# Three buffers of gathered rows, and GpSimd's and VectorE's tiles written out, in a recommendation tower

### Which function is being tuned?

```python
e = jnp.stack([tbl_0[ids[:, 0]], ..., tbl_25[ids[:, 25]]], axis=1)      # 1024 x 26 x 32
x1 = jnp.einsum('bik,bjk,hij->bhk', e, e, W1) + b1[None, :, None]       # H = 128
x2 = jnp.einsum('bik,bjk,hij->bhk', x1, e, W2) + b2[None, :, None]      # H = 128
z = jnp.sum(jnp.concatenate([x1, x2], axis=1), axis=-1)                 # 1024 x 256
h = jnp.maximum(jnp.concatenate([z, dense_ctx], axis=1) @ W_top1 + b_top1, 0.0)
h = jnp.maximum(h @ W_top2 + b_top2, 0.0)
y = h @ W_top3                                                          # 1024 x 1
```

### What does the change do?

`E` gets a third buffer. GpSimd's and VectorE's loops over pairs of tiles become straight code for the eight tiles. The gathers read `ids_all` directly, so `ids_now`, its copies, the two extra rows of `ids_all` and their memset go. GpSimd now waits once for the load of the later ids, and, before the gathers of a chunk of tile t (t of 3 or more), for VectorE's transpose of the same chunk of tile t-3. There is a semaphore of arrivals for each chunk and each of the three buffers.

```diff
--- before.py
+++ after.py
@@ -119,6 +119,7 @@
 
 
 HOT = 6
+E_TILES = 3
 HOT_ROWS = 125
 HOT_CHUNKS = 8
 HOT_STEPS = HOT * HOT_CHUNKS
@@ -200,7 +201,7 @@
         CS = [CS_EVEN, CS_ODD]
         C1S = [c[:, C1_AT:CSLOTS, :].rearrange("p l (h b) -> p (l h) b", h=2) for c in CS]
         W2T = sb("W2T", [128, F, H])
-        E = sb("E", [128, 2, F - HOT, K])
+        E = sb("E", [128, E_TILES, F - HOT, K])
         X_HOT = sb("X_HOT", [128, HOT, B // Q])
 
         flat_p = P0[0:HOT_ROWS].rearrange("p i c -> p (i c)")
@@ -216,8 +217,7 @@
         crossed = nc.dram_tensor("crossed", (N_CROSS, TILE), F32, kind="Internal").ap()
         W1s = sb("W1s", [128, MW])
         ident = sb("ident", [128, 128])
-        ids_all = sb("ids_all", [128, NT + 2, F], I32)
-        ids_now = sb("ids_now", [128, 2, F], I32)
+        ids_all = sb("ids_all", [128, NT, F], I32)
         cols = sb("cols", [128, 10])
         kb = sb("kb", [128, 2])
         gap = sb("gap", [128, F // 2])
@@ -268,10 +268,8 @@
         top_loaded = sem("top_loaded")
         ident_zero = sem("ident_zero")
         ident_ready = sem("ident_ready")
-        ids_staged = sem("ids_staged")
-        gathers_begun = sem("gathers_begun")
-
-        gathered = [[sem(f"gathered_{c}_{s}") for c in range(len(CHUNKS))] for s in ("even", "odd")]
+
+        gathered = [[sem(f"gathered_{c}_{e}") for c in range(len(CHUNKS))] for e in range(E_TILES)]
         zeroed = sem("zeroed")
         w1_step = sem("w1_step")
         pre_psum = sem("pre_psum")
@@ -412,30 +410,21 @@
                                     pattern=[[-1, 128]], channel_multiplier=1).then_inc(ident_ready, 1)
             pool.wait_ge(ids_first, 16)
 
-            def tile(n, s, begin):
-
-                if not begin:
-
-                    pool.wait_ge(ids_staged, 2 * (n - 1) + s + 1)
-
-                pool.sem_inc(gathers_begun, 1)
-                for f, c in ((f, c) for c in range(len(CHUNKS)) for f in gathered_fields(c)):
-                    i = ids_all[:, s, f:f + 1] if begin else ids_now[:, s, f:f + 1]
-                    nc.gpsimd.indirect_dma_start(
-                        out=E[:, s, f - HOT, :], out_offset=None, in_=tables[f],
-                        in_offset=bass.IndirectOffsetOnAxis(ap=i.bitcast(U32), axis=0),
-                    ).then_inc(gathered[s][c], 16)
-
-            for s in range(2):
-                tile(0, s, True)
-            with pool.Fori(1, NPAIR) as n:
-                for s in range(2):
-                    tile(n, s, False)
+            for t in range(NT):
+                if t == 2:
+                    pool.wait_ge(ids_loaded, 16)
+                for c in range(len(CHUNKS)):
+                    if t >= E_TILES:
+                        pool.wait_ge(xt_ready, X_STEPS * (t - E_TILES) + c + 2)
+                    for f in gathered_fields(c):
+                        nc.gpsimd.indirect_dma_start(
+                            out=E[:, t % E_TILES, f - HOT, :], out_offset=None, in_=tables[f],
+                            in_offset=bass.IndirectOffsetOnAxis(ap=ids_all[:, t, f:f + 1].bitcast(U32), axis=0),
+                        ).then_inc(gathered[t % E_TILES][c], 16)
 
         @block.vector
         def _(dve):
             nc.vector.memset(zero[:], 0.0).then_inc(zero_set, 1)
-            nc.vector.memset(ids_all[:, NT:NT + 2, :], 0).then_inc(zeroed, 1)
             dve.wait_ge(hot_loaded, 16)
 
             def one_hot(lo, hi):
@@ -474,7 +463,7 @@
                     nc.vector.memset(BD[s][K * q:K * q + K, :, q % 2, F], 1.0).then_inc(zeroed, 1)
             dve.wait_ge(hot_used, HOT_STEPS)
             nc.vector.memset(P[0][:, :, A:PCOLS:PCOLS - 1 - A], 1.0).then_inc(zeroed, 1)
-            dve.wait_ge(zeroed, 2 + 2 * Q)
+            dve.wait_ge(zeroed, 1 + 2 * Q)
             dve.wait_ge(hot_out, len(HOT_LAST))
 
             def fold():
@@ -529,8 +518,6 @@
                                 t, t, m_view(y * MW + at(u, w), (step_i(u), v - u), (1, n)), ALU.add)
                 last.then_inc(tc_step, 1)
 
-            dve.wait_ge(ids_loaded, 16)
-
             def tile(n, s, begin):
                 t = 2 * n + s
 
@@ -539,8 +526,8 @@
                     u, v = CHUNKS[c]
                     fields = gathered_fields(c)
                     lo = fields.start
-                    dve.wait_ge(gathered[s][c], 16 * len(fields) * (n + 1))
-                    nc.vector.transpose(XT[s][:, :, lo:v].rearrange("p i f -> p f i"), E[:, s, lo - HOT:v - HOT]
+                    dve.wait_ge(gathered[t % E_TILES][c], 16 * len(fields) * (t // E_TILES + 1))
+                    nc.vector.transpose(XT[s][:, :, lo:v].rearrange("p i f -> p f i"), E[:, t % E_TILES, lo - HOT:v - HOT]
                                         ).then_inc(xt_ready, 1)
                     dve.wait_ge(xt_ready, X_STEPS * t + c + 2)
                     if c == 0 and not begin:
@@ -581,18 +568,13 @@
                 layout(len(CHUNKS) - 1).then_inc(bd_ready, 1)
                 products(A, F).then_inc(p_ready, 1)
 
-                nc.vector.tensor_copy(ids_now[:, s, :],
-                                      ids_all[:, bass.ds(t + 2, 1), :].rearrange("p o f -> p (o f)")
-                                      ).then_inc(ids_staged, 1)
-
             tile(0, 0, True)
             fold()
             dve.wait_ge(tc_step, 2)
             nc.vector.memset(P[1][:, :, A:PCOLS:PCOLS - 1 - A], 1.0).then_inc(zeroed, 1)
             tile(0, 1, True)
-            with dve.Fori(1, NPAIR) as n:
-                for s in range(2):
-                    tile(n, s, False)
+            for t in range(2, NT):
+                tile(t // 2, t % 2, False)
 
         @block.scalar
         def _(act):
```

### Where does the old version spend its time?

The page is one execution under the profiler, slowest core; times in us unless marked ns, Lnnn a source line. Parts: engine busy times, 40 slices in busy tenths (PEclk is TensorE's granted clock), DMA queues, the critical chain, the costliest instruction groups (busy, mean ns, idle before and its releaser), DMA issues.

```text
span 265.0 us, 10541 instructions
## 1 busy us (share of the span) xinstructions
PE 229.0 (86%) x4472; PEld 187.4 (71%) x4472; DVE 180.6 (68%) x732; ACT 141.9 (54%) x319; POOL 162.7 (61%) x166
## 2 busy tenths in 40 slices
PE   0899999987038599999999899939997999999796
PEld 0334444456038589999999899939997999898695
DVE  2999996999999999969392959185929193910000
ACT  8745726988215257655575385416554763138613
POOL 4777777747777067777777777777877776000000
PEclk9999999999859869999999999986999999999999
DMA  5994010003222041310440333143104412502310
GB/s 143 292 317 147 15 15 12 12 12 78 37 66 48 5 85 26 103 17 15 95 111 13 60 73 85 31 82 102 15 15 101 102 17 56 130 0 47 82 52 1
DMA packets 36635, 18.00 MB, mean 68 GB/s; under 512 B 22353, under 2 KB 34639, under 8 KB 36592
## 3 DMA queue, kind: packets, MB, share of 16 engines
q1 hardware_dynamic: 31472, 14.72, 21.2%
q0 software_dynamic: 5120, 2.63, 6.3%
HBM read 12.81 MB, written 4.53 MB: 65 GB/s over the span
## 4 chain that ended last, share of the span: by engine, by line
PE 31%; POOL 29%; DVE 17%; issue 16%; ACT 4%; DMA 2%; SPq 0%; POOLq 0%; DVEq 0%
POOL E L424 29%; PE pZ L820 8%; PE pC L753 4%; DVE BD L550 3%; PE pX L769 3%; PE pZ L769 3%; ACT CS_ODD L651 2%; PE pC L811 2%; PE pX L824 2%; DVE P L567 2%; DVE arena L567 2%; PE pY L769 2%; DVE BD L554 2%; PE pC L791 2%; PE pY L875 2%
## 5 line engine op out<-in xcount | busy, mean ns | idle before, releaser
L424 POOL DMA_INDIRECT E<-in_tbl,ids_now x120 | 120.4, 1003 | 46.9 <-issue 36.0
L651 ACT COPY CS_ODD<-pC 128x432 f32<-128x432 f32 (+1 forms) x48 | 37.8, 918 | 27.5 <-PE pC L791 13.9
L424 POOL DMA_INDIRECT E<-in_tbl,ids_all x40 | 41.7, 1042 | 13.9 <-issue 11.9
L651 ACT COPY CS_EVEN<-pC 128x432 f32<-128x432 f32 (+1 forms) x48 | 38.5, 931 | 19.7 <-PE pC L811 14.7
L451 DVE TENSOR_SCALAR P<-CS_EVEN,row_no 125x1024 f32<-125x1024 int16 x48 | 32.4, 746 | 0.2 <-issue 0.2
L567 DVE TENSOR_TENSOR P<-XT 128x32 f32<-128x32 f32 (+6 forms) x104 | 32.4, 385 | 0.1
L567 DVE TENSOR_TENSOR arena<-arena 128x32 f32<-128x32 f32 (+6 forms) x104 | 32.2, 383 | 0.1
L820 PE MATMUL pZ<-CS_EVEN,arena 128*128 128x128 f32 x208 | 27.2, 284 | 0.0
L820 PE MATMUL pZ<-CS_ODD,arena 128*128 128x128 f32 x208 | 26.3, 279 | 0.0
L820 PEld LDWEIGHTS pZ<-CS_EVEN,arena 128*128 128x128 f32 x208 | 24.9, 195 | 0.6
L753 PE MATMUL pC<-W1s,W2T 128*128 128x508 f32 x52 | 25.1, 611 | 0.0
(11 more groups left out here) (94 smaller groups left out, 351.9 us busy)
## 6 DMA issues: line engine op xcount, KB each, us to landing
arena<-packed SPq DMA_DIRECT2D x8, 384.0 KB
E<-in_tbl,ids_now POOLq DMA_INDIRECT x120, 2.4
packed<-CS_EVEN SPq DMA_DIRECT2D x8, 196.0 KB
packed<-CS_ODD SPq DMA_DIRECT2D x8, 196.0 KB
CS_EVEN<-in_hot_ids SPq DMA_DIRECT2D x6, 256.0 KB, 5.1
W2T<-in_cw SPq DMA_DIRECT2D x4, 256.0 KB, 5.3
A<-in_w_top SPq DMA_DIRECT2D x2, 512.0 KB
CS_EVEN<-in_tbl SPq DMA_DIRECT2D x6, 112.0 KB
```

Source lines behind the costliest of these rows:

```text
L424: nc.gpsimd.indirect_dma_start(out=E[:, s, f - HOT, :], out_offset=None, in_=tables[f], in_offset=bass.IndirectOffsetOnAxis(ap=i.bitcast(U ...
L651: nc.scalar.copy(by_sample[:, j % 2, SPAN * (j // 2):SPAN * (j // 2 + 1)], c_bank(u)[:, 0:2 * SPAN * n_l].rearrange("p (i q l) -> p i q l" ...
```

### How long did it take before?

| | |
|---|---|
| median of 3 runs | 268.58 us (267.5 to 268.91) |
| profiled execution, its time | 266.8 us |
| its span | 265.0 us |
| TensorE (PE) busy | 229.0 us, 86% |
| VectorE (DVE) busy | 180.6 us, 68% |
| GpSimd (POOL) busy | 162.7 us, 61% |
| ScalarE (ACT) busy | 141.9 us, 54% |
| chain that ended last | PE 31%, POOL 29%, DVE 17%, issue 16% |
| granted TensorE clock, mean | 0.955 |
| granted clock from 170 to 180 us, and PE busy in it | 0.81, 5.80 of 10 us |
| granted clock from 180 to 190 us, and PE busy in it | 0.84, 10.00 of 10 us |
| 160 gathers (line 424), busy | 162.1 us in all |

### What was expected?

The prediction took GpSimd's gathers to pace the kernel from about 94 us to 203 us, with TensorE the next limit. TensorE's 6.5 us of idle time and 3 us of clock gave a 9.5 us gain; forecast 259.3 us, 256.5 to 264 us.

### What happened to the run time?

New time over old: 0.9624, so faster.

The changed kernel takes 258.33 us (median of 5 runs, 258.13 to 259.43), against 268.42 us for the kernel before (5 runs, 267.5 to 268.91). The ratio is 0.9624, with a 95% interval of 0.959 to 0.9658. The forecast was 259.3 us, with a range of 256.5 to 264 us.

The account below looks back on a forecast made before the run.

Parts of the forecast that it names:

- Two waits, 10.9 us, both before tile 3's gathers, are removed; gathers end about 11 us earlier.: GpSimd's two waits for copied ids, 10.9 us together, go; gathers of tiles 3 to 7 end about 11 us earlier.
- TensorE is the next limit; it gets back 6.5 us of idle time and 3 us of clock.: TensorE after 94 us: regains idle 0.7, 4.2 and 1.6 us before tiles 4 to 6, plus 3 us of lower clock.
- the sum of 9.5 us: TensorE's expected gain after 94 us: 6.5 us of idle time and 3 us of lower clock.
- what the gathers allow: Tile 6's start as set by gathers ending 11 us earlier: 191.5 us.
- what TensorE allows: Tile 6's start as set from TensorE's side: 193 us.
- From tile 6 on TensorE sets the end alone, 62.5 us.: From tile 6's start, 202.45 us before the change, to the end: TensorE alone is the limit, for 62.5 us.
- The first 94 us stay as they are.: Start of the kernel, where VectorE's fold holds TensorE up: no change expected in the first 94 us.
- The way to a slower kernel, code fetched late or a longer issue,: Written-out GpSimd and VectorE programs fetched late, or 0.3 us more issue per gather: about 290 us; chance of slower 0.03.
- The written-out code and the dropped copies: End of the loops and the eight small copies: perhaps a few tenths more; rival cause of the gain, no chance given.
- The third buffer: Rival in the experiments: the third buffer of gathered rows gave the gain; with two, 261 to 268 us; no chance given.

### Why was the prediction right?

**The cause.** The gain is GpSimd's wait. Before, the gathers of tile t were released by a copy at the end of VectorE's work on tile t-2. GpSimd stood still for 2.7 us before tile 2, until VectorE had made the last products of tile 0, and for 8.3 us before tile 3, because VectorE folded the weights between tiles 0 and 1 and so came late to tile 1. With everything of the change kept and only this release put back, the kernel took 269.1 us (ratio to the kernel before 1.0002, interval 0.9951 to 1.0054), against 269.1 us for the kernel before beside it; the changed kernel takes 258.3 us, against 268.4 us for the kernel before beside it. With all of the old kernel kept and only that copy moved ahead of the last products, tile 3's gathers began 3.3 us earlier and the kernel took 265.3 us.

**"Two waits, 10.9 us, both before tile 3's gathers, are removed; gathers end about 11 us earlier."** They went, and no new wait came. This term was too large, though: the shift was 9.9 us at tile 3's first gather (93.97 to 84.08 us), 9.0 us at the end of tile 6's last gather (198.24 to 189.23 us) and 8.7 us at tile 6's last transpose (199.56 to 190.90 us). Of the 10.9 us, 0.6 us stay as the usual 0.3 us between two gathers, in two places, and tile 2's 20 gathers took 0.4 us longer. The 80 gathers of tiles 3 to 6 took 1012 ns on average against 1001 ns before, 0.9 us in all, and the last of them landed 0.3 us more slowly.

**"TensorE is the next limit; it gets back 6.5 us of idle time and 3 us of clock."** The step holds, but the sum of 9.5 us was 1.8 us too large: in the traces tile 6 began 7.7 us earlier. The term that was mis-sized is above all the clock. From the first cube of tile 4 to that of tile 6 it took 51.1 us before (151.31 to 202.45 us) and 43.7 us after (151.09 to 194.77 us). Of these 7.5 us, 5.8 us are the stops before tiles 5 and 6, so that 1.7 us are left for the slower clock behind tile 5's start (0.81 and 0.84 in the two stretches from 170 us before, 1.00 after), where 3 us had been put. Ahead of tile 4 the stop of 0.7 us brought only 0.2 us, as tile 3's cube began 0.6 us later than before.

Nor are the parts independent. With the old release put back, the clock between 180 and 190 us was full, and tile 6 still began at 202.2 us, after a longer stop (3.8 us instead of 1.6 us). As long as the gathers pace the kernel, a slow clock or a stop ahead of their landing costs nothing. What the sum gives is one of two arrivals: the start of tile 6 is the later of what the gathers allow (191.5 us forecast; the layout ended at 193.8 us) and what TensorE allows (193 us forecast, 194.8 us measured). With two gathers fewer in each tile from tile 3 on, the kernel took 257.7 us, 0.7 us less, so the gathers pace it by about that much.

**"From tile 6 on TensorE sets the end alone, 62.5 us."** It took 62.8 us after.

**"The first 94 us stay as they are."** For TensorE's work, yes: the first cube of tile 1 began at 89.6 us before and at 89.8 us after. The clock varies there. The changed kernel's trace has a clock of 0.72 from 88 to 100 us and a span of 257.6 us; the same kernel with two buffers had 1.00 there and a span of 256.3 us. The kernel before had 0.72 too, and with the old release put back it was 0.86, with tile 6 at 202.2 us all the same: the stops behind swallowed the difference. Now TensorE runs nearly without a stop from there on, and of the 2.0 us by which the kernel with two buffers was ahead at tile 2's first cube (106.41 against 108.38 us) 1.3 us reach the end.

**Why the medians moved by 10.1 us and the traces by 7.4 us, and where luck came in.** The changed kernel's trace lies 1.1 us above its median (259.43 against 258.33 us), and that of the kernel before 1.6 us below its own (266.8 against 268.42 us); together these are the 2.7 us. The first goes with the clock of 0.72 from 88 to 100 us: the four other executions had a mean clock of 0.973 to 0.980, the traced one 0.960. For the second there is a likely reason, not shown for the kernel before itself: a stop right before tile 6 can be followed by a half-rate clock in the stretch that sets the end. With the old release put back it was 0.51 from 203 to 206 us after a stop of 3.8 us, and the rest of the span was 1.5 us longer than in the trace of the kernel before, where the stop was 1.6 us and the clock stayed at 1.00. The slowest executions of the kernel before (up to 271.1 us) were not traced, so how much of the spread is this stays open. The forecast took its 9.5 us from a trace that was 1.8 us faster than the median of 268.58 us from which it was subtracted. A sum too large by 1.8 us and 2.7 us between traces and medians that no term held nearly cancelled; that the time came out within 1 us is in part luck. The terms also add up to 268.58 - 9.5 = 259.1 us, and nothing is named for the other 0.2 us of the 259.3 us.

**The way to a slower kernel, code fetched late or a longer issue,** did not occur: the gap between gathers is 0.30 us in both kernels, and the instruction queues moved 43 packets before and 45 after. (Its own sum, 268.6 + 36 - 11, is 294 us and not about 290 us.)

**The written-out code and the dropped copies** gave nothing that can be seen while the gathers were released late (the ratio of 1.0002 above). That run can't show what they give once the gathers no longer pace the kernel, and the old loops and copies with the release at the transpose were not run, so a share of some tenths of a microsecond, as the prediction had it for them, is neither shown nor ruled out.

**The third buffer** played no part in the time: with two buffers the changed kernel took 258.5 us, and GpSimd waited for nothing of VectorE's. The Trainium skill, in "Perfetto Trace Analysis", section Optimization Strategy, says that a repeating gap on the engine that should be busy can mean too few buffers. Here it meant a buffer released late: with two buffers the stops before tiles 4 and 5 went as well, and 1.3 us before tile 6 stayed, where TensorE had come earlier and the layout was ready at 193.7 us, as with three (193.8 us).

### What carries over to other kernels?

When a producer waits for a buffer, look at which instruction of the consumer signals it: a signal at the last read can be worth as much as another buffer, above all where other work (here a fold of weights) stands between the last read and the end of the tile. One wait early in a chain of equal, back-to-back operations moves all of them, so its price is read at the last of them on the critical path, not at the wait. Price it as the later of two arrivals, what the producer allows and what the next engine allows. The stops and the slow clock of the engine that waits belong to the second of these alone, and what the clock costs is read between two points of the trace that both kernels share, not from a few slow groups. Where a trace is faster or slower than the median, say so before a difference read from it is taken off the median.

### What did the runs show of the hardware?

TensorE's clock after a stop wasn't the same from run to run. After a stop of 4.2 us the granted clock was 0.63 and 0.69 in the two 5 us stretches from 175 us (kernel before); after one of 4.3 us it was 0.66 and then 1.00 (changed kernel with the old release put back); after stops of 3.6 and 3.3 us (kernel before with the copy moved) it was 0.80 from 175 to 180 us and 0.65 from 200 to 203 us; after one of 1.6 us (kernel before) and one of 1.3 us (two buffers) it stayed at 1.00. In the first cube behind the stops of 4.2 and 4.3 us, matmuls that take 221 ns at full clock averaged 304 and 301 ns. The Trainium skill, in "TensorE: Matmul & The Clock Gate", Part 1, says that the gate has two levels, half and full rate, set by how busy the array has been lately. The trace agrees: with the old release put back, 0.51 for the stretch from 203 to 206 us is the 1.2 GHz level, and the 1.00 ahead of the stop the 2.4 GHz one.

A gather's own record, 0.94 to 1.2 us, ends before its rows are there: in the chains of the kernel before, of the changed kernel with the old release and of the kernel before with the copy moved, tile 6's rows landed 2.24, 3.13 and 3.25 us after the last gather's start. The same skill, in "Perfetto Trace Analysis", section DMA Instruction — SWDGE (GPSIMD), says that the profiled end is the last descriptor written and not the last byte moved. The trace agrees. These landings vary by 1 us, as much as the slack that the changed kernel has left at tile 6.
